# An expert layer with its softmax and first top eight beside the norm, a self-attention with its queries kept on chip, and a recurrence in spans of 32

## The diff under test

Expert layer: the norm's loop is written out. VectorE adds the gate's bias and takes each chunk's maximum in one operation, ScalarE copies the turned tokens and takes the exponentials of the first three images in four pieces of 784 each, and VectorE and GpSimd pick the first pair's top eight there. The scaling by the inverse sum moves from the 3136-wide weights to the pooled rows and the outputs. Pooling reads `weights` directly, waits for the last pair's rows alone and accumulates in PSUM, and the first two groups' weights (`AHEAD`) are loaded beside it.

Self-attention: the transposed tokens of all images stay on chip in `zt`. The scores read their queries there, key tiles are copied out of it, and the store to memory and the query loads are gone. The spread inverse sums have two chunk buffers.

Recurrence: spans of 32 tokens.

```diff
 # expert_choice, norm block
+            nc.gpsimd.memset(exp_parts[:, :, :], 0.0).then_inc(cleared, 1)
+            pool.wait_ge(rest_done, 1)
+            nc.gpsimd.tensor_tensor(weights[:, 0, :], weights[:, 0, :], rest[:, :], ALU.subtract)
...
+        TOP_AT, REST_AT = 16, 18
...
+            def take_logits(i):
+                b, c = divmod(i, CPI)
+                dve.wait_ge(logit_done, i + 1)
+                if b >= 2:
+                    dve.wait_ge(exp_done, (b - 1) * PIECES)
+                nc.vector.tensor_scalar(logits[:, b % 2, c * CHUNK:(c + 1) * CHUNK], logit_ps[:, i % 2, 0:CHUNK],
+                                        gate_b[:, 0:1], None, ALU.add, ALU.max,
+                                        accum_out=chunk_max[:, i:i + 1]).then_inc(logit_out, 1)
+                if c == CPI - 1:
+                    dve.wait_ge(logit_out, i + 1)
+                    nc.vector.tensor_reduce(largest[:, b:b + 1], chunk_max[:, b * CPI:(b + 1) * CPI], AX, ALU.max)\
+                        .then_inc(max_done, 1)
...
+            for s in range(STEPS):
+                if 0 <= s - 4 < CHUNKS:
+                    norm.dve_normalise(dve, s - 4, (s - 4) % norm.SLOTS, ((turned, 1),))
+                if s < CHUNKS:
+                    norm.dve_centre(dve, s, s % norm.SLOTS)
+                if 0 <= s - 6 < CHUNKS:
+                    take_logits(s - 6)
+                    if s - 6 == TOP_AT:
+                        dve.wait_ge(exp_done, 2 * PIECES)
+                        nc.vector.max(top[:, :], weights[:, 0, :]).then_inc(top_done, 1)
+                    if s - 6 == REST_AT:
+                        dve.wait_ge(top_done, 1)
+                        nc.vector.match_replace(rest[:, :], top[:, :], weights[:, 0, :], 0.0).then_inc(rest_done, 1)
...
+            for s in range(STEPS):
+                if 0 <= s - 6 < CHUNKS:
+                    copy_z(s - 6)
+                if 0 <= s - 1 < CHUNKS:
+                    norm.act_square(act, s - 1, (s - 1) % norm.SLOTS)
+                if 0 <= s - 3 < CHUNKS:
+                    norm.act_inverse(act, s - 3, (s - 3) % norm.SLOTS)
+                b, x = divmod(s - 7 - (CPI - 1), CPI)
+                if 0 <= b < B - 1 and x < PIECES:
+                    exponential(b, x)
 # the block "expert_soft" (maxima, exponentials) is gone; pooling block
+        @block.sync
+        def _(sp):
+            for i in range(AHEAD):
+                load_w1(sp, i, i)
+            sp.wait_ge(bias1_zeroed, 1)
+            for i in range(AHEAD):
+                load_bias1(sp, i, i)
+            for i in range(AHEAD):
+                load_w2(sp, i, i)
...
+            w = weights[:, 1, :]
+            dve.wait_ge(exp_done, 1)
+            nc.vector.max(top[:, :], w).then_inc(chain, 1)
+            dve.wait_ge(chain, 1)
+            nc.vector.match_replace(rest, top[:, :], w, 0.0).then_inc(chain, 1)
+            dve.wait_ge(chain, 2)
+            for c in range(CPI):
+                cols = slice(c * CHUNK, (c + 1) * CHUNK)
+                nc.vector.tensor_tensor(w[:, cols], w[:, cols], rest[:, cols], ALU.subtract).then_inc(weights_done, 1)
...
-            pipelined(pe, STEPS, [(1, turn), (2, pool_tokens)])
+            for s in range(STEPS + 1):
+                if s < STEPS:
+                    turn(s)
+                if s >= 1:
+                    pool_tokens(s - 1)
 # self_attention
-    zt_dram = nc.dram_tensor("self_zt", [PARTS, C, TOKENS], FP32).ap()
+    zt = sb("zt", [C, PARTS, TOKENS], FP32R)
...
-            pipelined(sp, CHUNKS, [(0, store_zt), (1, store_z)])
+            pipelined(sp, CHUNKS, [(0, store_z)])
...
-    query_t = sb("query_t", [C, PARTS, 2 * N], FP32R)
-    inverse_row = sb("inverse_wide", [C, N])
-    diag = sb("diag", [ROWS, 2, 4, ROWS])
+    inverse_row = sb("inverse_wide", [C, 2, CHUNK])
+    diag = whole[:, :, :].rearrange("p c n -> p (c n)")[:, 0:8 * ROWS].rearrange("p (u t q) -> p u t q", u=2, t=4)
...
                     sp.dma_start(key_t[:, u, :, 0:rows].bitcast(FP32),
-                                 zt_dram[:, :, bass.ds(b * N + j * ROWS, rows)].rearrange("x c n -> c x n"))\
+                                 zt[:, :, bass.ds(b * N + j * ROWS, rows)].bitcast(FP32))\
...
-        for c in range(CPI):
-            load_queries(0, c)
...
                 mm = nc.tensor.matmul(score_ps[:, c, 0:CHUNK], key_t[:, u, k, :],
-                                      query_t[:, q, bass.ds(b % 2 * N + (c0 + c) * CHUNK, CHUNK)],
+                                      zt[:, q, bass.ds(b * N + (c0 + c) * CHUNK, CHUNK)],
 # recurrence
-    SPAN = 64
+    SPAN = 32
```

More of the change, by code:

```diff
@@ L1628, in expert_choice @@
     sb, ps, sem = allocators(nc, ctx, "expert")
-    z = sb("z", [TILE, TILES, C])
+    PIECES = 4
+    PIECE = N // PIECES
+    EXPS_EARLY = (B - 1) * PIECES
     weights = sb("weights", [C, PAIRS, N])
+    exp_parts = sb("exp_parts", [C, PAIRS, PIECES])
     exp_sum = sb("exp_sum", [C, PAIRS])
+    exp_inv = sb("exp_inv", [C, PAIRS])
+    largest = sb("largest", [C, B])
     bias2 = sb("bias2", [C, E])
@@ L1634, in expert_choice @@
     pooled_t = sb("pooled_t", [C, B, E])
[L1636 to L1706, removed]
@@ new lines, in expert_choice, with _, project @@
+    scope = ExitStack()
+    first_half = ctx.enter_context(scope)
+    sb_half = allocators(nc, first_half, "expert_half")[0]
+    z = sb_half("z", [TILE, TILES, C])
+    logits = sb_half("logits", [C, 2, N])
+    with ExitStack() as own:
+        norm = Norm(nc, own, "expert", resid, mean_w, eps)
+        sb1, ps1, sem1 = allocators(nc, own, "expert_in")
+        gate = sb1("gate", [C, 2, E])
+        gate_b = sb1("gate_b", [C, 1])
+        chunk_max = sb1("chunk_max", [C, CHUNKS])
+        rest = sb1("rest", [C, N])
+        top = sb1("top", [C, 8])
+        turned_ps = ps1("turned_ps", [TILE, 2, 4, C])
+        logit_ps = ps1("logit_ps", [C, 2, BANK])
+        gate_in = sem1("gate_in")
+        cleared = sem1("cleared")
+        turned = sem1("turned")
+        z_out = sem1("z_out")
+        logit_done = sem1("logit_done")
+        logit_out = sem1("logit_out")
+        max_done = sem1("max_done")
+        neg_done = sem1("neg_done")
+        exp_done = sem1("exp_done")
+        top_done = sem1("top_done")
+        rest_done = sem1("rest_done")
+        block = own.enter_context(nc.Block())
+        TOP_AT, REST_AT = 16, 18
+        STEPS = CHUNKS + 7
+        @block.sync
+        def _(sp):
+            for h in range(2):
+                sp.dma_start(gate[:, h, :], io["gate_w"]).then_inc(gate_in, 16)
+                sp.dma_start(gate_b[h * E:(h + 1) * E, :], io["gate_b"]).then_inc(gate_in, 16)
+            sp.dma_start(bias2[:, :], io["bias2"]).then_inc(biases, 16)
+        @block.gpsimd
+        def _(pool):
+            nc.gpsimd.memset(exp_parts[:, :, :], 0.0).then_inc(cleared, 1)
+            pool.wait_ge(rest_done, 1)
+            nc.gpsimd.tensor_tensor(weights[:, 0, :], weights[:, 0, :], rest[:, :], ALU.subtract)
+        @block.tensor
+        def _(pe):
+            pe.wait_ge(gate_in, 64)
+            def project(i):
+                u = i % 2
+                pe.wait_ge(norm.normed_done, i + 1)
+                at_least(pe, logit_out, i - 1)
+                nc.tensor.matmul(logit_ps[:, u, 0:CHUNK], gate[:, :, :].rearrange("p h e -> p (h e)"),
+                                 norm.normed[:, u, :], start=True, stop=True).then_inc(logit_done, 1)
+                at_least(pe, z_out, i - 1)
+                for t in range(4):
+                    mm = nc.tensor.transpose(turned_ps[:, u, t, :], norm.normed[:, u, t * TILE:(t + 1) * TILE],
+                                             ident[:, :])
+                mm.then_inc(turned, 1)
+            for s in range(STEPS):
+                if s < CHUNKS:
+                    norm.pe_mean(pe, s, s % norm.SLOTS)
+                if 0 <= s - 5 < CHUNKS:
+                    project(s - 5)
+                if 0 <= s - 2 < CHUNKS:
+                    norm.pe_var(pe, s - 2, (s - 2) % norm.SLOTS)
+        @block.vector
+        def _(dve):
+            dve.wait_ge(gate_in, 64)
+            def take_logits(i):
[10 more added lines that the diff above has]
+                        .then_inc(max_done, 1)
@@ new lines, in _, with copy_z, exponential @@
+        @block.scalar
+        def _(act):
+            nc.scalar.preload_act_table_set("natural_log_exp_and_others")
+            act.wait_ge(cleared, 1)
+            def copy_z(i):
+                act.wait_ge(turned, i + 1)
+                nc.scalar.activation(z[:, i * 4:i * 4 + 4, :], turned_ps[:, i % 2, :, :], ACT.Copy).then_inc(z_out, 1)
+            def exponential(b, x):
+                rows = slice(b % 2 * E, b % 2 * E + E)
+                cols = slice(x * PIECE, (x + 1) * PIECE)
+                act.wait_ge(neg_done, b + 1)
+                nc.scalar.activation(weights[rows, b // 2, cols], logits[rows, b % 2, cols], ACT.Exp,
```

(157 more changed lines are left out.)

34 lines of the change are left out of this document (8 added, 26 removed).

## The program it belongs to

```python
# expert layer on n = ln(t): E = 64, K = 8, hidden 512
probs = softmax(n @ gate_w.T + gate_b, axis=tokens)          # per image and expert
topv, topi = top_k(probs over the tokens, 8)                 # each expert picks 8 tokens
pooled = sum_k n[topi] * topv
out = gelu([pooled, 1] @ weight1) then [., 1] @ weight2      # per expert
t = t + (out * topv) added at the tokens topi
# self-attention, no projections
n = ln(t);  t = t + softmax(n @ n.T) @ n                     # per image
# recurrence over the tokens of each image, on ln(t)
Wx = batchnorm(ln(t) @ W.T);  y_s = sigmoid(Wx_s + y_(s-1) @ V.T);  t = t + y
```

## Baseline

| | |
|---|---|
| time, median of 3 runs | 3235.46 us (3230.98 to 3240.17) |
| profiled execution, own time | 3248.59 us |
| its span | 3246.8 us |
| PE / DVE / ACT / POOL busy | 88% / 71% / 55% / 24% |
| DMA | 239.96 MB, mean 74 GB/s |

### Profiler output for the unedited kernel

One profiled execution on the slowest core, in us unless ns is written; L12 is line 12 of the kernel. 1 busy time (PEld: TensorE's weight loads), 2 busy tenths in 40 slices (PEclk: granted clock), 3 DMA queues, 4 the chain that ended last, 5 costly groups with the idle time before them and its releaser, 6 DMA issues. The chain is left out here.

```text
span 3246.8 us, 62438 instructions
## 1 busy us (share of the span) xinstructions
PE 2870.5 (88%) x16186; PEld 2062.4 (64%) x16186; DVE 2300.2 (71%) x7026; ACT 1775.2 (55%) x4154; POOL 781.7 (24%) x881
## 2 busy tenths in 40 slices
PE   6799997799999999897888478589999999999887
PEld 4477774355555555456764344388888888798556
DVE  4499995687787868366766524678888788888643
ACT  2499992355555555464447212555545555555474
POOL 5388881023333232213320000200020110200100
PEclk9799999799999999999999798899999999999998
DMA  8622225310100100121100092831322322212101
GB/s 241 182 68 68 67 66 140 96 33 17 32 17 15 33 13 11 39 50 33 35 28 0 27 361 75 279 124 55 90 82 57 102 65 60 77 48 65 26 0 79
DMA packets 285291, 239.96 MB, mean 74 GB/s; under 512 B 55022, under 2 KB 262149, under 8 KB 283266
## 3 DMA queue, kind: packets, MB, share of 16 engines
q1 hardware_dynamic: 280610, 220.74, 22.9%
q0 software_dynamic: 4560, 17.79, 1.9%
HBM read 168.59 MB, written 80.17 MB: 77 GB/s over the span
## 5 line engine op out<-in xcount | busy, mean ns | idle before, releaser
L2363 ACT ACTIVATE self_whole<-self_score_ps,self_shift 128x448 f32<-128x448 f32 (+1 forms) x700 | 445.2, 636 | 417.6 <-PE self_score_ps L2285 396.1
L927 PE MATMUL chan_out_ps<-chan_probs,chan_scaled 128*128 128x448 f32 (+1 forms) x1400 | 651.4, 549 | 10.8 <-ACT chan_part L991 9.6
L2285 PE MATMUL self_score_ps<-self_query_t,self_key_t 128*128 128x448 f32 (+1 forms) x2100 | 555.8, 374 | 36.3 <-DMA self_key_t<-self_zt 35.4
L2304 PE MATMUL self_out_ps<-self_probs,self_key 128*128 128x448 f32 (+1 forms) x2100 | 552.1, 372 | 9.2 <-DVE self_probs L2406 9.0
L948 DVE TENSOR_SCALAR_CACHE_REDUCE chan_probs<-chan_score_ps 128x448 f32<-128x448 f32 (+1 forms) x700 | 427.0, 621 | 160.8 <-PE chan_score_ps L916 145.2
L916 PE MATMUL chan_score_ps<-chan_g_row,chan_f_cols 96*128 96x448 f32 (+1 forms) x700 | 497.6, 718 | 20.4 <-DMA chan_values<-hh_scratch 17.0
L2406 DVE TENSOR_TENSOR self_probs<-self_whole,self_probs 128x448 fp32r<-128x448 f32 (+1 forms) x700 | 452.6, 647 | 23.9
L2285 PEld LDWEIGHTS self_score_ps<-self_query_t,self_key_t 128*128 128x128 f32 x2100 | 396.7, 191 | 88.4 <-issue 50.5
L2304 PEld LDWEIGHTS self_out_ps<-self_probs,self_key 128*128 128x128 f32 (+1 forms) x2100 | 396.3, 190 | 56.2 <-DVE self_probs L2406 10.9
L985 ACT ACTIVATE chan_probs<-chan_probs,chan_neg_max 128x3136 f32<-128x3136 f32 (+1 forms) x100 | 291.0, 2910 | 206.8 <-DVE chan_neg_max L955 206.8
L2404 DVE CAST self_probs<-self_whole 128x448 fp32r<-128x448 f32 (+1 forms) x700 | 292.0, 417 | 149.1 <-ACT self_whole L2363 133.2
(11 more groups left out here) (321 smaller groups left out, 4454.2 us busy)
## 6 DMA issues: line engine op xcount, KB each, us to landing
expert_mlp_w<-in_weight SPq DMA_DIRECT2D x32, 1024.0 KB, 9.6
self_key_t<-self_zt SPq DMA_DIRECT2D x192, 128.0 KB, 2.2
self_key<-self_z SPq DMA_DIRECT2D x192, 128.0 KB
window_values<-window_strip SPq DMA_DIRECT2D x112, 150.0 KB
self_zt<-self_in_zt SPq DMA_DIRECT2D x28, 448.0 KB
self_z<-self_in_z SPq DMA_DIRECT2D x28, 448.0 KB, 3.9
self_query_t<-self_zt SPq DMA_DIRECT2D x28, 448.0 KB, 4.2
window_strip<-window_v POOLq DMA_DIRECT2D x16, 630.0 KB, 7.7
```

The lines of the kernel that those rows point to most:

```text
L927: mm = nc.tensor.matmul(out_ps[:, n % 2, 0:CHUNK], scaled[0:rows_of(t), u, m, :], probs[0:rows_of(t), u, m, c * CHUNK:(c + 1) * CHUNK], st ...
L2285: mm = nc.tensor.matmul(score_ps[:, c, 0:CHUNK], key_t[:, u, k, :], query_t[:, q, bass.ds(b % 2 * N + (c0 + c) * CHUNK, CHUNK)], start=(x ...
L2304: mm = nc.tensor.matmul(out_ps[:, c, 0:CHUNK], key[0:rows, u, k, :], probs[0:rows, u, q, c, :], start=(first and x == 0), stop=(last and x ...
L2363: nc.scalar.activation(whole[0:rows, c, :], score_ps[0:rows, c, 0:CHUNK], ACT.Exp, bias=shift[0:rows, 0:1], accum_out=sums[0:rows, u, c:c ...
```

## Timing with the edit

The kernel now needs 2.6% less time.

The changed kernel takes 3151.95 us (median of 4 runs, 3148.74 to 3155.53) against 3234.7 us for the kernel before on the same chip: a ratio of 0.9736 (95% interval 0.9702 to 0.977; the two medians alone give 0.9744), 83 us less. The forecast was 3147 us, 3112 to 3180.

What follows compares the result with a forecast made beforehand. The prediction saw TensorE idle around the expert and self-attention norms, with weight loads bounding the mixing and probably pacing the recurrence. Savings of 46, 28 and 14 us sum to 88 us, giving 3147 us, range 3112 to 3180.

Steps and rivals of the forecast that it cites:

- shares of 46, 28 and 14: Forecast net savings in us for the expert layer, self-attention and the recurrence, summing to 88 us.
- The serial stretch behind the norm: Expert layer, between norm and pooling: TensorE idle from about 1776 to 1821 us; about 39 us go, 6 left for barriers.
- What the norm pays for it: Expert norm: ScalarE's twelve pieces of exponentials and VectorE's top eight, added there, charged at 6 us.
- Weights loaded during pooling: Expert mixing, bound by weight loads: 4 of 32 MB land under the pooling, 11.5 us, and 2 of start-up.
- The norm was held back by its stores: Self-attention norm: waits for stores; with half of them gone it becomes bound by VectorE, 10 us shorter.
- The start: Self-attention after its norm: TensorE idles about 20 us while stores drain and queries load; 12 us go.
- The tiles: Self-attention tiles: later query loads go, saving 6 us.
- The forecast's own way to lose: Self-attention: on-chip tile loads come later than from memory; 0.6 us wait on each of 200 key tiles, 3267 us; slower 0.03.
- The term: Recurrence: 80 steps at 1.05 us become 48 at 1.45 us, 70 instead of 84 us, saving 14 us.
- The price of the narrow step: Recurrence before: 1.05 us for a step of 98-wide matmuls, with weight loads busy 8.94 of 10 us.
- that of the wide one: Recurrence after: 1.45 us a step of twice the width, if weight loads set the pace and partly hide the doubling.

## Afterwards

### Why the prediction was right, with its parts mis-sized

**The cause.** The kernel got 83 us faster because three stages that run one after the other each lost idle or loading time: by the traces 31 us in the expert layer, 35 in self-attention, 21 in the recurrence. With the recurrence put back alone the kernel took 3175.72 us and with the expert layer put back alone 3179.74 us, 24 and 28 us more than the changed kernel's 3151.95 us. Run again beside these two, the kernel before took 3239.77 and 3241.54 us; against that they gain 64 and 62 of the 83 us, which makes the parts 19 and 21 us. So the whole times place a part to within some 10 us. The traces are closer, though the changed expert layer alone took 270.3 to 275.3 us from one execution to another. Self-attention was not put back alone; 31 to 43 us are left for it. The forecast of 88 us met the sum with shares of 46, 28 and 14: one part came out too large and two too small, and they made up for each other. That the sum came within 5 us is in part luck.

**The serial stretch behind the norm: right.** The forecast took 39 us out of the 45 us in which maxima, exponentials, top eights and scalings ran with TensorE idle. The stretch fell from 45.7 to 1.9 us, and pooling grew by 3.0 us, most of it TensorE's wait of 2.6 us for the first transposed copy, behind the last image's exponentials on ScalarE: 40.8 us.

**What the norm pays for it: mis-sized, 6 us forecast, 18.9 measured.** The forecast charged ScalarE's twelve pieces of exponentials and one top eight as added work beside a busy TensorE. It left out two waits. VectorE worked through its line in order, and its top eight of the first pair was placed where ScalarE had not finished the second image: VectorE stood for 5.4 us, and with it the centring and the norm. And GpSimd's one subtraction of 7.14 us shut out a VectorE operation with both operands in SBUF, which took 5.93 us instead of 0.62. With that subtraction cut into seven the norm took 96.0 us instead of 101.8; with the top eight two chunks later as well, 92.3 us; the remaining 9.3 us are what the forecast called 6, and some 3 of them are the exponentials of the first two images, by the distance from chunk to chunk (3.0 and 3.4 us beside them, 2.69 without). Behind the 5.3 us without matmuls TensorE's granted clock was 0.66 in a window of 10 us, so it ran a part of it at the lower of its two levels (1.2 and 2.4 GHz), and a pair of matmuls took 1.86 instead of 0.92 us.

The Trainium skill's page "SBUF — State Buffer", section "Who interferes with whom", states that a VectorE instruction with two SBUF inputs contends with a GpSimd instruction that reads SBUF, and that the pair of ports they share is an exclusive lock. This trace agrees: 5.93 us beside an instruction of 7.14 us, at most 1.34 us beside instructions of 448 elements, and an unchanged 0.62 us for the operation with one operand in PSUM.

**Weights loaded during pooling: 13.5 us forecast, 9.8 measured.** Two groups did land early, and the gap before the mixing fell from 7.7 to 1.9 us; but from 1800 to 1820 us the DMA engines then stood idle (2 GB/s in the window of 1800 to 1810), since both buffers were full, and the mixing itself, at 372 GB/s, shortened by only 4.0 us, from 105.7 to 101.7. That last figure is rough: the same code of the mixing took 98.0 to 101.7 us in the executions of the changed form, and 104.1 and 105.7 in those of the old.

**Self-attention: right in kind, 28 us forecast, 35 measured.** The norm was held back by its stores: without the second one it lost 7.1 us, 10 forecast, and with that store put back it took 102.0 us instead of 92.2. It was to be bound by VectorE afterwards, which was busy 8.09 us in 10 in a window of it. The start lost 9.6 us, 12 forecast; with the store put back but no query loads it took 12.2 us, against 20.8 before, so the query loads were most of it. The tiles lost 18.5 us where 6 were forecast for the query loads. In the kernel before TensorE waited 14.6 us there for key tiles, in three holes above all, and went on at half its pace after the longer two (1.48 us for three matmuls, 0.78 elsewhere). With the key tiles read from memory again but the queries on chip, the tiles took 900.3 us against 899.4: it was not the tiles' new source. What it was is not shown to the end. Two of the holes (5.30 and 4.81 us) lie behind query loads, as the forecast had it, but the third (2.85 us) has none within 200 us ahead. In all three the seven loads that spread the inverse sums of the image before were under way at once, and the change took these apart too. The forecast has no term for them; neither kind of load was put back alone. The forecast's own way to lose, tiles coming late out of the on-chip copy, did not arise: they land in 2.2 us either way.

**Recurrence: right in kind, 14 us forecast, 21 measured.** The term was 84 us for 80 steps against 70 for 48, at 1.05 and 1.45 us a step. Measured, a step took 1.089 us before and 1.365 us after, which is 87.1 and 65.5 us for the steps. The slow first steps and the restart behind the warm-up came on top with much the same in both, 4.3 and 4.9 us, so the whole row went from 91.4 to 70.4 us. The price of the narrow step, read from one full window, was too low and that of the wide one, supposed, too high; that 70 us came out for the row is luck, since the wide step's surplus stood in for the 4.9 us that the sum left out.

That loading weights paced the narrow steps fits the traces, but no run changed the loads. The records of matmuls started 0.112 us apart at 98 columns, 0.166 at 196 and, with spans of 28, 0.189 at 224. The wider two cost 0.85 and 0.84 ns a column, the narrow one 1.14, beside weight loads busy 8.94 us in 10. The spacing is not all of the narrow step either: eight records make 0.89 us of its 1.089 us, and the other 0.20 us are pauses, of which 0.04 us are left at 196 columns. So doubling the columns made a step only 1.25 times as long. With spans of 28, 44 steps of 224 columns, a step took 1.515 us and the row got 1.5 us longer, so 32 is the best of the three spans measured.

The Trainium skill's page "TensorE: Matmul & The Clock Gate", section "Back-to-back issue gap", states that in a stream of weight loads and matmuls both set the spacing. The traces agree in kind: at 98 columns the records start 0.112 us apart, more than the 0.083 us that 0.85 ns a column would give.

### What to carry to other kernels

Work moved beside a stage that is full in one engine pays twice: in its own time, and in the place it takes in the in-order line of the engine that feeds the full one; look at what each moved operation waits for at that place, and move it two steps later before calling the overlap paid for. A long GpSimd operation on SBUF beside VectorE operations with two SBUF operands is worth cutting to the size of these. Where a change takes away two kinds of loads at once, put each back alone before one of them is called the cause. Where a sum of several parts comes out right, cut both traces at the stages before believing the parts.

### What the runs showed of the hardware that was not expected

One GpSimd subtraction of 3136 columns took 7.14 us; seven of 448 took 9.20 us from first start to last end beside the same VectorE work, and still saved the norm 5.8 us. A copy of a 128 KB key tile from one place in SBUF to another landed no sooner (2.2 us) than the same tile from memory (2.3 us).
